# A graph stage run straight instead of in a hardware loop, with ScalarE's copies and TensorE's comparisons moved in the order

## The chip, the core and the metric

The kernel runs on one core of a Trainium2 chip. The metric is the device time of one execution in microseconds (us), of which the median of several is taken. The core has five engines with their own instruction queues: TensorE (PE, with its weight loads as PEld), VectorE (DVE), ScalarE (ACT), GpSimd (POOL) and SyncE (SP, which issues the DMAs here). Each works through its queue in the order in which it was written, and they wait for one another on semaphores.

## The reference, cut to what matters

The whole is a two-layer transformer-like block on x (16 items of 32 tokens by 512). The change touches only its first stage, a graph network on point clouds, one cloud of 512 points with 32 features for each of the 16 items. Four sorted orders (Morton and Hilbert curves) give each point 10 neighbours by each method:

```python
inds_sorted = _sorted_indices(coords.transpose(0, 2, 1))      # 4 methods
inds_list = [_window_inds(s) for s in inds_sorted]            # 10 neighbours each
g1 = _get_graph_features(f0, inds_list, perm1, W_lin1, b_lin1)
h1 = _lrelu(_instance_norm(jnp.einsum('oc,bnkc->bonk', W_conv1, g1), (2, 3)))
feats1 = h1.max(axis=-1)
g2 = _get_graph_features(feats1.transpose(0, 2, 1), inds_list, perm2, W_lin2, b_lin2)
h2 = _lrelu(_instance_norm(jnp.einsum('oc,bnkc->bonk', W_conv2, g2), (2, 3)))
h3 = jnp.einsum('oc,bcn->bon', W_conv3, jnp.concatenate([feats, feats1, h2.max(axis=-1)], axis=1))
return _lrelu(_instance_norm(h3, (2,)))
```

`_get_graph_features` gathers each point's neighbours, takes the differences to the point itself, and does attention over the 10 neighbours in 8 heads of 32 (scores, softmax, weighted sum), then a linear map. The second layer needs the finished first layer of the same item.

## The kernel before

`graph_layers` prepares weights and the ranks of the first four items (`first_ranks`) and then calls `graph_rows`: once with `first=True`, which only gathers the features of item 0, and then in a hardware loop, `nc.Fori(0, LAT // NS)`, of four passes. A pass holds four items (NS = 4): eight *runs*, first layer of the four items (runs 0 to 3), then second layer of the four (runs 4 to 7). Each pass is a block of its own: all engines start it together, end it together, and `release` clears the semaphores and sets a barrier.

A run has six *steps* (k = 0 to 5, `BATCH_U`: five steps of 8 units and one of 3; the run's 43 units cover its points). The engines' loops all go over `steps`, 48 with new work and 6 more in which the pipeline drains. In a step:

- GpSimd, two steps ahead, forms the differences of gathered neighbours (`differences`, L698), SyncE copies them to `apart` (L658);
- TensorE does `scores` (a mask product L956, then L963), `values` (L980), and the `attention` of two steps earlier (L997), which needs the weights that VectorE transposed (`turn_weights`, L1102);
- VectorE does `shift` (maxima and subtraction, L1080 to L1084), the outputs of two steps earlier (`keep_outputs`, L1114 and on), the transpose, and `normalise`;
- ScalarE puts the weights in place (`put_in_place`, L809), does the exponential (L868), in the second layer squares two outputs (`square`, L822, of two steps earlier), and copies the next step's values out of PSUM (`keep_values`, L792).

Once per run come the preparations of the next run. TensorE gathers its features with permutation matrices, in step 1 (`gather_early`) and step 2 (`gather_late`, L889, with the centre copies L915), and swaps them in step 3 (`swap`, L924). ScalarE copies the results out of PSUM banks 2 and 3: `keep_raw` (L770 to L774) after the gather, `keep_sorted` (L780, L783) after the swap. Both stand in `take_over(q)`, which handles the step after the current one. So `keep_raw` stands in ScalarE's queue one step ahead of the TensorE step that it waits for. The finished run's means, variances and features are worked out in steps 1 to 5 of the run after it (`moments`, `average` L1007, `deviations`, `variance`, `normalise_features` L844, `leak_features` L1184). After a second layer there is also `convolve` (24 products, L1022 to L1024) and the normalised row `finish_rows` (L851), stored by SyncE.

First-layer runs also rank the keys of an item of the next pass: 16 *comparisons* (`compare`, two products of 4 and 6 rows by 512 columns at L464 into PSUM bank 2 or 3 in turn), each followed by ScalarE's `take_sign` (L801). A comparison waits for the sign of the one before the last. They stand after `values`: 4 in step 0, 6 in step 4, 6 in step 5. From the ranks GpSimd builds the permutation matrices (`place`, L472, 16 for each item): three or one in each step of runs 0 and 1 for items 2 and 3 of the same pass, and 8 in each second-layer run for items 0 and 1 of the next pass. In the last pass the ranks, the last matrices and the last gather wrap round to items that nobody needs.

Of the kernel before, what the change touches and what calls it, by code (L numbers as in the profile page):

```python
# [416 lines left out]
def graph_layers(nc, g, d):  # L417
    with ExitStack() as st:
# [28 lines left out]
        graph_rows(nc, g, d, w, s, 0, first=True)  # L447
        with nc.Fori(0, LAT // NS) as it:
            graph_rows(nc, g, d, w, s, it)


def load_table(sp, d, table, b, sem):

    for m in range(METHODS):
        sp.dma_start(flat(table[HD * m:HD * m + RK_ROWS]).bitcast(F32),
                     d.ranktab[bass.ds(b * METHODS + m, 1), :].rearrange("a (k n) -> (a k) n", k=RK_ROWS)).then_inc(sem, 16)
# [93 lines left out]
def graph_rows(nc, g, d, w, s, it, first=False):  # L550
# [8 lines left out]
    runs = 2 * NS  # L559
# [3 lines left out]
    rank_at = {0: range(0, 4), 4: range(4, 10), 5: range(10, UNITS)}  # L563
# [4 lines left out]
    def group(r):  # L568

        return r // runs * NS + r % NS  # L570

    def places(r, k):


        if r < 2:
            return [(2 + r, i) for i in range(3 * k, 3 * k + 3 if k < NB - 1 else UNITS)]
        if layer(r):
            x, half = divmod(r - NS, 2)
            return [(x, UNITS // 2 * half + i) for i in (range(2 * k, 2 * k + 2) if k < 2 else (k + 2,))]
        return []  # L580
# [41 lines left out]
    def held(q):  # L622
        return q - NS * NB
# [4 lines left out]
    with nc.Block() as block:  # L628
        @block.sync
        def _(sp):  # L630
            def store_rows(j):
                sp.wait_ge(s.out, j + 1)
                sp.dma_start(d.xatt[bass.ds(it * (NS * TOK) + j * TOK, TOK), :], w.o32[:, :]).then_inc(s.stored, 16)

            def load_features(j):

                tile = 0 if first else (it + j // NT) & (NT - 1)
                for c in range(NCH):
                    sp.dma_start(w.feat0[C_IN * c:C_IN * (c + 1), j % NS, :],
                                 g.xn[C_IN * (j % NT):C_IN * (j % NT + 1), bass.ds(tile, 1), P * c:P * (c + 1)]  # L640
                                 .rearrange("p a n -> p (a n)")).then_inc(s.feat, 16)

            def load_ranks(x):
# [3 lines left out]
                load_table(sp, d, w.rk[:, x % 2], (it * NS + NS + x) & (LAT - 1), table_sem(x))  # L647
# [21 lines left out]
            for step in range(steps):  # L669
                r, k, done = at_step(step)  # L670
                set_apart(step + 2)
                if k == 3 and r + 1 < NS:
                    load_ranks(r + 1)
                if k == 1 and NS + 2 <= r <= runs:
                    store_rows(r - NS - 2)
                    if r == NS + 2:
                        load_features(NS)
            store_rows(NS - 1)
            sp.wait_ge(s.stored, 16 * NS)

        @block.gpsimd
        def _(pool):
# [35 lines left out]
            def split(r):  # L718
# [3 lines left out]
                if layer(r):  # L722
                    pool.wait_ge(s.turned, r % NS + 1)
# [1821 lines left out]
```

## Time and profile before

| | before |
|---|---|
| median of 3 executions | 3575.7 us (3573.66 to 3588.5) |
| profiled execution, its own time | 3581.01 us |
| its span, first to last instruction | 3578.9 us |
| mean granted TensorE clock | 0.829 of 2.4 GHz |
| the four passes of the graph stage | 235.96 to 1890 us of the span |

The span is one execution on the profiler; 2.1 us of the execution's own time lie outside it. A clock of 1.00 is 2.4 GHz and 0.50 is 1.2 GHz; a figure between is a mean of the two over a stretch. A line's "idle before" is the time for which its engine did nothing ahead of it, with what ended that.

### The profile page before, as it was taken

Reading aid. Unit: us, or ns where it says so; the run is one execution under the profiler, and the core shown is the slowest. Engines: PE = TensorE matmul, PEld = TensorE weight load, DVE = VectorE, ACT = ScalarE, POOL = GpSimd, SP = SyncE. Lnnn points to the kernel's source line nnn. Section 1 sums busy time; section 2 is a strip of 40 time slices with the busy share of each in tenths; the row PEclk is TensorE's granted clock in tenths of the full one; section 3 lists DMA queues with packets and bytes.
Section 4 is the critical chain, followed back from the end, with each engine's and each line's share of the span. In section 5 each row is a group of like instructions: output and inputs, shape, how many; then the busy total and the mean of one; then the engine's idle time right before and its main releaser. Section 6 shows DMA issues by size and latency. Waiting matters only on the chain. (4 is left out here: it accounts for less than half of the span.)

```text
span 3578.9 us, 97911 instructions
## 1 busy us (share of the span) xinstructions
PE 2859.4 (80%) x40312; PEld 1706.1 (48%) x40312; DVE 2407.1 (67%) x5131; ACT 1705.4 (48%) x3791; POOL 1636.9 (46%) x2077
## 2 busy tenths in 40 slices
PE   0068987688868989599874797999999999998556
PEld 0034566455644566345653343555555555553343
DVE  6558887588757878487873663777777777762452
ACT  0046666466646666366651343555555555552210
POOL 1038464666539465574640413555565555540000
PEclk6557888688867788777876899999999999999756
DMA  0101111111101111111100301000000000002001
GB/s 25 32 22 43 40 36 28 35 46 37 34 24 42 41 37 35 26 41 38 38 24 32 118 24 50 26 14 27 15 19 23 14 27 15 15 3 94 12 0 31
DMA packets 65746, 114.69 MB, mean 32 GB/s; under 512 B 21163, under 2 KB 29103, under 8 KB 61622
## 3 DMA queue, kind: packets, MB, share of 16 engines
q1 hardware_dynamic: 65270, 108.12, 10.8%
q8 instruction: 326, 5.34, 0.7%
q14 instruction: 150, 1.23, 0.1%
HBM read 50.48 MB, written 6.13 MB: 16 GB/s over the span
## 5 line engine op out<-in xcount | busy, mean ns | idle before, releaser
L698 POOL TENSOR_TENSOR a_x<-a_sorted,a_centre 128x240 f16<-128x240 f32 (+1 forms) x768 | 433.2, 594 | 438.9 <-PE ps L980 405.3
L792 ACT COPY a_values<-ps 128x512 f32<-128x512 f32 (+2 forms) x528 | 283.0, 574 | 260.2 <-PE ps L980 258.2
L472 POOL TENSOR_SCALAR a_perm<-g_targets,a_rank 128x512 bf16<-128x512 f16 x256 | 403.2, 1583 | 0.3
L980 PE MATMUL ps<-a_wnei,a_x 128*32 128x128 f16 (+1 forms) x11008 | 327.4, 273 | 63.6 <-ACT a_values L792 58.8
L1820 POOL TENSOR_SCALAR at_pr<-at_pr,at_sum 128x544 f32<-128x544 f32 x128 | 210.2, 1642 | 334.3 <-DVE at_sum L2019 334.3
L997 PE MATMUL ps<-a_fullT,a_values 128*32 128x32 f32 (+1 forms) x11008 | 297.5, 230 | 67.8 <-DVE a_fullT L1102 64.3
L997 PEld LDWEIGHTS ps<-a_fullT,a_values 128*32 128x32 f32 (+1 forms) x11008 | 275.9, 146 | 126.6 <-DVE a_fullT L1102 73.4
L980 PEld LDWEIGHTS ps<-a_wnei,a_x 128*32 128x32 f16 x11008 | 244.4, 110 | 111.1 <-ACT a_values L792 87.2
L809 ACT ACTIVATE a_full<-a_e,g_own 128x320 f32<-128x320 f32 (+1 forms) x576 | 266.3, 531 | 16.4 <-DVE a_e L1093 14.3
L1080 DVE TENSOR_REDUCE a_e<-ps 128x160 f32<-128x480 f32 (+1 forms) x352 | 211.9, 637 | 79.1 <-PE ps L963 75.8
L1102 DVE STREAM_TRANSPOSE a_fullT<-a_full 128x1024 f32<-128x1024 f32 x192 | 217.8, 1134 | 38.3 <-ACT a_full L809 32.5
L1928 ACT ACTIVATE at_sqf<-ps 128x512 f32<-128x512 f32 x128 | 76.4, 597 | 295.8 <-PE ps L1554 295.8
L464 PE MATMUL ps<-a_rk 4*128 4x512 bf16 (+1 forms) x512 | 198.8, 521 | 16.3 <-ACT ps L801 16.1
L963 PE MATMUL ps<-a_apart,a_x 128*32 128x128 f16 x5504 | 164.6, 249 | 58.2 <-DMA a_apart<-a_x 57.9
L956 PE MATMUL ps<-g_mask,g_identb 128*128 128x512 bf16 x352 | 162.0, 460 | 34.1 <-issue 31.1
L963 PEld LDWEIGHTS ps<-a_apart,a_x 128*32 128x32 f16 x5504 | 92.8, 106 | 172.3 <-issue 102.6
L801 ACT ACTIVATE ps<-ps 128x512 f32<-128x512 f32 x256 | 149.6, 585 | 41.8 <-PE ps L464 38.5
L1993 DVE SCALAR_TENSOR_TENSOR at_kT<-ps,at_kT 128x512 f16<-128x512 f32 x128 | 88.5, 691 | 119.0 <-ACT at_kT L1931 116.8
L1947 ACT ACTIVATE at_V<-ps 128x512 f16<-128x512 f32 x128 | 76.4, 597 | 181.9 <-PE ps L1554 181.9
L1114 DVE SCALAR_TENSOR_TENSOR a_h<-ps,a_scale,a_cterm 128x240 f32<-128x240 f32 (+1 forms) x288 | 125.9, 437 | 49.3 <-PE ps L997 45.6
L1815 POOL TENSOR_TENSOR at_sq<-at_sqf,at_sq 128x512 f16<-128x512 f32 x128 | 148.3, 1159 | 10.6
L1903 PE MATMUL ps<-at_PT,at_V 128*128 128x256 f16 x640 | 120.0, 274 | 30.0 <-issue 29.2
(480 smaller groups left out, 7296.5 us busy)
## 6 DMA issues: line engine op xcount, KB each, us to landing
a_apart<-a_x SPq DMA_DIRECT2D x768, 64.0 KB, 2.0
g_xn<-in_ctxT SPq DMA_DIRECT2D x16, 1024.0 KB, 4.8
pl_wq<-in_wq SPq DMA_DIRECT2D x8, 1024.0 KB, 6.4
po_wo<-in_wo SPq DMA_DIRECT2D x8, 1024.0 KB, 4.8
e_wb<-in_e_wb SPq DMA_DIRECT2D x2, 1024.0 KB
ca_wk<-in_wk SPq DMA_DIRECT2D x1, 2048.0 KB, 12.2
ca_wv<-in_wv SPq DMA_DIRECT2D x1, 2048.0 KB, 16.8
scratch_v_lat<-pl_vout SPq DMA_DIRECT2D x8, 256.0 KB, 2.4
```

The lines of the kernel that those rows point to most:

```text
L464: ins = pe.matmul(out, table[k, 2 + t, P * c:P * (c + 1)], table[k, t, :], start=(t == 0), stop=(t == 1), skip_group_check=True)
L472: eng.tensor_scalar(w.perm[:, x, m, c, :], g.targets[:, :], w.rank[:, x, i:i + 1], None, ALU.is_equal).then_inc(s.perm, 1)
L698: ins = pool.tensor_tensor(custom(x16, HD * U_MAX * h, [[HD, nu], [KNN, 3], [1, KNN]]), custom(window, F_COLS * h + at, [[3, nu], [1, 3], ...
L792: act.copy(w.values[:, q % 3, us[0] * cols:(us[-1] + 1) * cols], g.ps[:, 4 + i % 2, 0:len(us) * cols]).then_inc(s.vkept, 1)
L809: ins = act.mul(custom(w.full[:, :], KNN * a, [[HD, slots(q)], [1, KNN]]), w.e[:, q % 2, 0:slots(q), :], g.own[:, a:a + 1])
L956: pe.matmul(g.ps[:, bank, :], g.identb[:, :], flat(g.mask), start=True, stop=False, skip_group_check=True)
L963: ins = pe.matmul(g.ps[HD * h:HD * (h + 1), bank, at:at + P], w.x16[:, q % 2, h, u, :], custom(w.apart[:, q % 2], (h * U_MAX + u) * HD, [[ ...
L980: ins = pe.matmul(g.ps[HD * h:HD * (h + 1), 4 + i % 2, at:at + cols], w.x16[:, q % 2, h, u, :], w.wnei[l][:, part, h, :], start=(part == 0 ...
L997: ins = pe.matmul(g.ps[row:row + o, 6, at:at + HD], w.values[:, q % 3, slot * o:(slot + 1) * o], w.fullT[:, q % 2, HD * slot:HD * (slot + ...
L1080: dve.tensor_reduce(w.e[:, q % 2, a:b, :], custom(g.ps[:, bank, :], 0, [[HD, b - a], [1, KNN], [KNN, 3]]), AX.X, ALU.max).then_inc(s.packe ...
L1102: dve.transpose(w.fullT[:, q % 2, 0:HD * slots(q)], w.full[:, 0:HD * slots(q)]).then_inc(s.attn, 1)
L1820: pool.tensor_scalar(t.pr[:, j % 2, :], t.pr[:, j % 2, :], t.sum[:, j % 2, 1:2], None, ALU.mult).then_inc(s.prob, 1)
```

## The change

1. **One straight run.** The loop goes; `graph_rows` covers all 32 runs in one block, in the same order. Indices that depended on the loop's register are constants. What belongs to a following item is done only if there is one: no comparisons in the last four first-layer runs, no matrices for items beyond the 16th, no gather after the last run.
2. **ScalarE's copies.** `keep_raw` and `keep_sorted` leave `take_over` and stand in the step itself (k = 2 and 3), after the exponential and `square`, before the next step's `keep_values`.
3. **Comparisons spread.** In each step that has them they are dealt over three turns: after the scores, after the values, after the attention. Steps 4 and 5 have 2, 2, 2; step 0 has 2, 2, 0. ScalarE's signs follow: the first turn's before `keep_values`, the second's after, the third's after the exponential.

```diff
-        graph_rows(nc, g, d, w, s, 0, first=True)
-        with nc.Fori(0, LAT // NS) as it:
-            graph_rows(nc, g, d, w, s, it)
+        graph_rows(nc, g, d, w, s, first=True)
+        graph_rows(nc, g, d, w, s)
...
-    runs = 2 * NS
+    runs = 2 * LAT
...
-    rank_at = {0: range(0, 4), 4: range(4, 10), 5: range(10, UNITS)}
+    rank_at = {0: ((0, 1), (2, 3), ()), 4: ((4, 5), (6, 7), (8, 9)), 5: ((10, 11), (12, 13), (14, 15))}
...
+    def compares(r):
+        return not layer(r) and group(r) + NS < LAT
+    def ranks(r, k, turn):
+        return rank_at[k][turn] if compares(r) and k in rank_at else ()
...
@@ gpsimd
                 if k == 0:
-                    split(r + 1)
-                    if layer(r):
-                        pool.wait_ge(s.gathered, r)
-                        pool.wait_ge(s.ranked, UNITS * ((r - NS) // 2 + 1))
+                    if r + 1 < runs:
+                        split(r + 1)
+                    for n, _ in places(r, k)[:1]:
+                        if n >= NS:
+                            pool.wait_ge(s.gathered, second(n - NS))
+                            pool.wait_ge(s.ranked, UNITS * (n - NS + 1))
@@ scalar, take_over(q)
+                take_signs(q, 0)
                 for n in range(len(pieces(q))):
                     keep_values(q, n)
-                if not layer(r):
-                    for i in rank_at.get(k, ()):
-                        take_sign(r, i)
-                if k == 2:
-                    keep_raw(r + 1)
-                if k == 3:
-                    keep_sorted(r + 1)
+                take_signs(q, 1)
@@ scalar, one step
                     act.activation(flat(e), flat(e), ACT.Exp, scale=INV_SQRT_HD).then_inc(s.exped, 1)
+                    take_signs(step, 2)
                 square(step - 2)
+                if k == 2 and r + 1 < runs:
+                    keep_raw(r + 1)
+                if k == 3 and r + 1 < runs:
+                    keep_sorted(r + 1)
                 take_over(step + 1)
@@ tensor, compare(r, i)
                 if i == 0:
                     pe.wait_ge(table_sem(x), 16 * METHODS * (x // 2 + 1))
+                    if r:
+                        pe.wait_ge(s.sorted, r)
...
@@ tensor, one step
                     scores(step)
+                    compare_some(r, k, 0)
                     values(step)
-                    if not layer(r):
-                        for i in rank_at.get(k, ()):
-                            compare(r, i)
+                    compare_some(r, k, 1)
                 attention(step - 2)
+                if step < NQ:
+                    compare_some(r, k, 2)
```

## Rows read from the trace of the kernel before

**Rows 1.** The profile page, part 1: busy time and share of the span of each engine.

```profile
...
PE 2859.4 (80%) x40312; PEld 1706.1 (48%) x40312; DVE 2407.1 (67%) x5131; ACT 1705.4 (48%) x3791; POOL 1636.9 (46%) x2077
...
```

**Rows 2.** First and last of four passes: length, busy per engine (instructions), granted clock, DMA.

```profile
...
235.96:646.84 410.88, 332.36 (x8093) 219.94 (x8093) 307.31 (x680) 243.37 (x610) 243.63 (x368) 0.81 0.15 36
1475.81:1890.00 414.19, 341.83 (x8092) 225.50 (x8092) 309.20 (x680) 243.17 (x609) 244.09 (x368) 0.78 0.15 36
...
```

**Rows 3.** Second pass by run, its last step, drain and restart last; columns as above.

```profile
...
646.84:699.73 52.89, 40.47 (x916) 21.64 (x916) 30.77 (x52) 27.86 (x68) 46.54 (x65) 0.66 0.19 46
699.73:741.61 41.88, 36.69 (x1015) 20.60 (x1009) 35.21 (x76) 29.19 (x76) 38.96 (x50) 0.83 0.18 43
741.61:783.27 41.66, 38.37 (x1009) 21.47 (x1008) 34.49 (x76) 28.65 (x75) 21.59 (x42) 0.79 0.20 50
783.27:825.67 42.40, 38.38 (x1009) 21.38 (x1008) 34.67 (x76) 28.71 (x75) 17.86 (x37) 0.78 0.17 41
825.67:871.62 45.95, 39.93 (x989) 28.95 (x988) 36.04 (x83) 28.37 (x68) 28.62 (x44) 0.83 0.13 32
871.62:924.59 52.97, 48.01 (x1017) 35.48 (x1015) 43.86 (x101) 32.06 (x81) 30.38 (x46) 0.80 0.15 37
924.59:975.66 51.07, 46.13 (x1017) 34.80 (x1016) 41.76 (x95) 31.53 (x78) 31.29 (x47) 0.83 0.15 36
975.66:1015.22 39.56, 36.92 (x892) 26.96 (x891) 31.62 (x71) 26.17 (x63) 22.11 (x30) 0.87 0.13 32
1015.22:1058.68 43.46, 18.99 (x248) 16.43 (x247) 18.42 (x55) 11.88 (x31) 7.90 (x13) 0.66 0.02 6
...
```

**Rows 4.** TensorE at the second pass's end: start, duration, instruction, idle before.

```profile
...
1015.22 0.38 PE L956 MATMUL ps<-g_mask,g_identb 128*128 128x512 bf16 x1
...
1032.79 1.47 PE L997 MATMUL ps<-a_fullT,a_values 128*64 128x32 f32 x24 [3.99 <-DVE a_fullT L1102]
1037.67 1.02 PE L1007 MATMUL ps<-a_mv,g_avg 128*128 128x1 f32 x4 [3.42 <-DVE a_mv L1145]
...
1058.68 0.61 PE L956 MATMUL ps<-g_mask,g_identb 128*128 128x512 bf16 x1 [10.86 <-issue]
...
```

**Rows 5.** ScalarE in the middle of a second-layer run.

```profile
...
944.39 0.59 ACT L770 COPY a_raw<-ps 128x512 f32<-128x512 f32 x1 [2.81 <-PE ps L889]
...
945.95 1.48 ACT L809 ACTIVATE a_full<-a_e,g_own 128x320 f32<-128x320 f32 x3
...
948.77 1.05 ACT L792 COPY a_values<-ps 128x512 f32<-128x512 f32 x2
...
955.74 0.68 ACT L780 COPY a_sorted<-ps 128x276 f32<-128x276 f32 x2 [4.60 <-PE ps L924]
...
958.55 0.49 ACT L822 ACTIVATE a_squares<-a_h,a_pivot 128x240 bf16<-128x240 f32 x1
...
```

**Rows 6.** VectorE there.

```profile
...
945.82 0.49 DVE L1084 TENSOR_TENSOR a_e<-a_e,a_rmax 128x320 f32<-128x320 f32 x1
...
```

**Rows 7.** TensorE there.

```profile
...
949.39 1.11 PE L980 MATMUL ps<-a_wnei,a_x 128*32 128x256 f16 x32 [1.88 <-ACT a_values L792]
...
```

**Rows 8.** TensorE in the comparisons of a first-layer run.

```profile
...
812.42 1.20 PE L464 MATMUL ps<-a_rk 4*128 4x512 bf16 x4 [1.16 <-ACT ps L801]
...
818.42 5.50 PE L464 MATMUL ps<-a_rk 4*128 4x512 bf16 x12
...
```

**Rows 9.** Two short stretches among those comparisons, columns as in group 2.

```profile
...
811.00:814.40 3.40, 2.06 (x8) 0.33 (x7) 3.33 (x6) 3.25 (x10) 3.24 (x9) 1.00 0.01 2
817.80:821.20 3.40, 3.40 (x35) 1.08 (x24) 3.25 (x7) 1.92 (x6) 2.93 (x6) 0.50 0.12 28
...
```

**Rows 10.** Groups of instructions by line: count, busy us, mean ns, idle.

```profile
...
L472 POOL TENSOR_SCALAR a_perm<-g_targets,a_rank 128x512 bf16<-128x512 f16 x256 | 403.2, 1583 | 0.3
...
L464 PE MATMUL ps<-a_rk 4*128 4x512 bf16 (+1 forms) x512 | 198.8, 521 | 16.3 <-ACT ps L801 16.1
...
L889 PE MATMUL ps<-a_perm,a_parts 128*32 128x512 bf16 x1584 | 100.5, 388 | 3.5 <-POOL a_parts L729 3.4
...
```

More of the change, by code:

```diff
@@ L547, in first_ranks, with graph_rows @@
         release(nc, s)
-def graph_rows(nc, g, d, w, s, it, first=False):
-    runs = 2 * NS
+def graph_rows(nc, g, d, w, s, first=False):
+    runs = 2 * LAT
     NQ = runs * NB
@@ L568, in group, with second @@
     def group(r):
-        return r // runs * NS + r % NS
+        return r // (2 * NS) * NS + r % NS
+    def second(n):
+        return n // NS * 2 * NS + NS + n % NS
+    def compares(r):
+        return not layer(r) and group(r) + NS < LAT
+    def ranks(r, k, turn):
+        return rank_at[k][turn] if compares(r) and k in rank_at else ()
     def places(r, k):
-        if r < 2:
-            return [(2 + r, i) for i in range(3 * k, 3 * k + 3 if k < NB - 1 else UNITS)]
         if layer(r):
-            x, half = divmod(r - NS, 2)
-            return [(x, UNITS // 2 * half + i) for i in (range(2 * k, 2 * k + 2) if k < 2 else (k + 2,))]
-        return []
+            n, half = (group(r) // NS + 1) * NS + r % NS // 2, r % 2
+            some = [UNITS // 2 * half + i for i in (range(2 * k, 2 * k + 2) if k < 2 else (k + 2,))]
+        else:
+            n = group(r) + 2 if r % NS < 2 else LAT
+            some = range(3 * k, 3 * k + 3 if k < NB - 1 else UNITS)
+        return [(n, i) for i in some] if n < LAT else []
     def variances(r):
@@ L671, in _ @@
                 set_apart(step + 2)
[L672 to L679, printed above, removed]
+                if k == 3 and r + 1 < runs and compares(r + 1):
+                    load_ranks(group(r + 1))
+                if k == 1 and 2 <= r <= runs and layer(r - 2):
+                    j = group(r - 2)
+                    store_rows(j)
+                    if j + NS < LAT:
+                        load_features(j + NS)
+            store_rows(LAT - 1)
+            sp.wait_ge(s.stored, 16 * LAT)
         @block.gpsimd
@@ L895, in gather_early @@
                 pe.wait_ge(s.parts, made(r))
-                if r in (2, 3):
-                    pe.wait_ge(s.perm, UNITS * (r - 1))
-                if r == runs:
-                    pe.wait_ge(s.perm, UNITS * 3)
+                if not layer(r) and group(r) >= 2:
+                    pe.wait_ge(s.perm, UNITS * (group(r) - 1))
                 if made(r) > 1:
                     pe.wait_ge(s.sorted, made(r) - 1)
-                if not first and r <= NS:
-                    pe.wait_ge(s.ranked, UNITS * (r - 1) + rank_at[0][-1] + 1)
+                if not first and compares(r - 1):
+                    pe.wait_ge(s.ranked, UNITS * group(r - 1) + rank_at[0][1][-1] + 1)
                 gather_some(r, range(GATHER_EARLY))
@@ L912, in gather_late @@
                     feat = w.feat0[:, x, :]
-                    pe.wait_ge(s.feat, 16 * NCH * (1 if first else NS if r == runs else NS - 1))
+                    pe.wait_ge(s.feat, 16 * NCH * (1 if first else group(r)))
                 for h in range(HEADS):
```

53 lines of the change are left out of this document (29 added, 24 removed).

## The prediction, on record before the kernel was run

> **What bounds the kernel now.** The page's table of engines comes first: TensorE is busy for 80% of the span, VectorE for 67%, and no other engine for half of it [rows 1]. Such shares mix stages, so the next view is the table of stretches. The first of the four passes of the graph stage takes 411 us and the last 414, with TensorE busy for 332 and 342 us [rows 2]; the four together are nearly half of the span. The third view cuts the second pass by run [rows 3]. A quiet first-layer run takes 42.0 us (mean of the third and fourth), a second-layer run 45.95 to 52.97. The last row is the one to stop at: from the last scores of the pass to the first of the next lie 43.46 us, with TensorE busy for 19. The timeline there [rows 4] shows short products with waits between them for VectorE's small chains (3.99, 3.42 us), and at the end 10.86 us in which nothing that the trace can name is waited for: barrier, clearing and restart.
>
> Inside a pass two engines set the pace by turns. TensorE is busy for 38.4 of a 42 us first-layer run, VectorE for 34.6. In second-layer runs it is 46 to 48 against 42 to 44 of 51 to 53. GpSimd matters in two places: in the first run of a pass it is busy for 46.54 of 52.89 us and in the second for 38.96 of 41.88 [rows 3], because it builds matrices there, 1.58 us each [rows 10].
>
> **The seams.** The straight run has three seams fewer. What would stand at a seam is an ordinary step 5 of a second-layer run: the seventh run took 51.07 us and the eighth 39.56 up to its step 5, so that step takes 51.07 - 39.56 = 11.5 us. A seam saves 43.5 - 11.5 = 32 us, three save 96. The work of the drain does not vanish: it goes into the next first-layer run, as the finished run's statistics and its 24 convolution products. Second-layer runs show its price: with a finished second layer behind them they take about 52.0 (52.97, 51.07), with a finished first layer 45.95, so 6.1 us. A quiet first-layer run with it would take 42.0 + 6.1 = 48.1. The first run of a pass takes 52.89 now, part of it refilling, but GpSimd's 46.5 us of work stay in it. I take 50, so 3 us saved at each seam (0 to 5), 9 in all. Seams: **-105** (-94 to -112).
>
> **The last pass.** Four first-layer runs lose 16 comparisons each. Six back to back took 5.50 us, 0.92 each [rows 8], so 14.7 us of TensorE's 38.4 go from a run. VectorE's 34.6 us then bind, with some waits 37. That is 5 us off in the third and fourth run. In the first two GpSimd's matrices remain (46.5 and 39.0 busy), so 4 each. Together **-18** (-6, if VectorE keeps its waits, to -30). The last gather goes: 1584 products, 100.5 us, are 33 gathers, so 3.0 us each [rows 10], and its copies and swap beside it: **-4** (0 to -6). The 32 matrices for nobody are 32 x 1.58 = 51 us of GpSimd, which has time in second-layer runs (30 of 51 us busy), so they are hidden now. What they may cost is VectorE's speed beside them: **-3** (0 to -8).
>
> **The comparisons.** In step 4 they stand behind a queue on ScalarE: `keep_sorted`, weights, exponential, copies of values, and only then the signs. TensorE waits 1.16 us for the first sign, with the attention behind it [rows 8]. Spread, two comparisons run before the values, two before the attention, two after it, and each sign hides behind one of these. Against this stands a new wait: the first comparison of step 4 needs `keep_sorted`, and is now ahead of the values; with the copies moved back as well I expect 0.5 us there. In step 5 the first comparison waits for the ninth's sign, which now stands behind the exponential, with scores done and values queued behind it: about 1 us. The gain in step 5 is that attention and features no longer stand behind six comparisons. I take 2.5 us off in the third and fourth run of a pass, 1 in the second, none in the first, where GpSimd is full: 6 in a pass, three passes with comparisons: **-18**. Bounds: all waits for signs and the finished features gone, 40; or the new waits as long as the old ones cost, and the runs 1.5 us longer, +18.
>
> The clock speaks on this too. In a stretch in which TensorE did little but comparisons the granted clock was 1.00, then it fell, and 3.4 us of comparisons with TensorE busy throughout had 0.50 [rows 9]. So a solid block of these 4-row products did not bring full clock, and mixing them with scores and values can help or spoil the mixture. By the Trainium skill ("TensorE: Matmul & The Clock Gate", Part 1) activity releases the throttle and idle time brings it back. By that rule a busy block should run at full clock; the row disagrees, and the measurement decides. With the page's rule the spread would change the sum by nothing but the waits; by the row it has the two-sided bound above.
>
> **The copies, second layer.** This is where I expect a loss. ScalarE waits 2.81 us for the gather before `keep_raw` at 944.39 and goes on to the weights at 945.95, to the squares after that, and to the values' copies at 948.77 [rows 5]. TensorE waits 1.88 us for these copies [rows 7]. It looks as if the wait for the gather were the cause. But the exponential needs VectorE's subtraction, which ends at 945.82 + 0.49 = 946.31 [rows 6], and the squares need the two outputs that VectorE makes next, an estimated 1 us later, at 947.3. Exponential and squares fill the 1.3 us from the end of the weights (945.95 + 1.48) to 948.77, and the gather's copies take about as much of the 1.56 us from 944.39 to 945.95. Put after the squares, these copies delay those of the values: 947.3 + 1.3 + 1.3 = 949.9 instead of 948.77, 1.1 us later. TensorE's values and the attention, swap and average behind them go with it, and VectorE, which waits for the average. In step 3 `keep_sorted` (begun at 955.74, after a wait of 4.60) goes behind the squares at 958.55, whose outputs VectorE makes only after the average. So the sorted features and step 4's copies come later as well, by about 1.2 us, and part of that falls into waits that are there anyway. I take 1.5 us for each of 16 runs: **+24**. Bounds: nothing, if GpSimd's or VectorE's other waits take it up, to 2.5 us each, +40. The cover that would make it free is VectorE's 8 to 10 idle us per run. In first-layer runs there are no squares, and the move is part of the sum above.
>
> Moved with nothing to pay: the DMAs are the same ones in the same order on SyncE's queue, except the loads for the following items, which no longer wrap; the new waits of GpSimd ahead of its matrices are for gathers and ranks of an earlier pass or run, over by then.
>
> **Sum**: -105 - 18 - 4 - 3 - 18 + 24 = -124 us. The profiled execution took 3581.0 us (span 3578.9), so 3457; the median shown is 5.3 us lower, so **3452 us**.
>
> **Rivals.**
> - *The copies cost nothing and the spread gives double.* For it: ScalarE loses 7.4 us of waits in each run [rows 5], and with its weights earlier VectorE may never stand. Against it: the squares. Time: 3452 - 24 - 18 = 3410.
> - *The spread costs.* The comparisons stand ahead of values and attention, and the clock stays low over longer stretches; each first-layer run with comparisons gets 1.5 us longer. For it: [rows 9]. Against it: TensorE's waits in step 4. Time: 3452 + 36 = 3488, and with the copies at their dearest 3504.
> - *The seams give little.* If the drain's chains, now in the path of the next run, hold it as they hold the drain, only barrier and restart go. Those 10.86 us and a refill of as much give some 20 us a seam: 3452 + 36 + 9 = 3497. With the spread's cost also, 3533. Against it: second-layer runs digest the same chains for 6.1 us.
> - *Slower than before: the clock.* The passes have a mean clock of about 0.79 [rows 2], so 58% of their time at the full level, of 413 us a pass with TensorE busy for 82%. The same mask product takes 0.38 us at one level and 0.61 at the other [rows 4], 1.6 times. Should comparisons among the other products hold the clock at its lower level throughout, each pass pays 0.58 x 413 x 0.82 x 0.6 = 118 us, 470 in all, and the time is 3452 + 470 = 3922. It decides from 124 + 18 us on, at about a third of that: a mean clock near 0.70. Against it: second-layer runs and the last pass have no comparisons.
>
> **Chances.** Forecast as sized (3430 to 3470) 0.42; copies free and spread doubled (about 3385 to 3430) 0.27; spread costs or seams give less (3470 to 3535) 0.26; no change within 0.5% 0.01; slower 0.04. Half a per cent, 18 us, is about what a measurement of this kernel tells from no change. The range that leaves out 2 in 10 is 3395 to 3505; it takes in the terms' bounds but not all at once.
>
> **What the changed kernel's profile would show.** No seam with 10 us of TensorE's idle time released by nothing; eight runs in 365 to 385 us; in the last four first-layer runs no comparisons, and some 37 us each in the last two. Waits of ScalarE before the raw copy near zero, but longer waits of TensorE for the values' copies in step 3 of second-layer runs, and `keep_sorted` behind the squares. In first-layer runs steps 4 and 5 shorter by 2 us together. Wrong would make it: second-layer runs that do not get longer (then VectorE's slack took the delay up), or a mean clock in the passes that moves by more than 0.05.

## The result and the profile after

| | before | after |
|---|---|---|
| median of 4 executions each, same chip | 3577.61 us | 3475.84 us (3467.66 to 3479.76) |
| ratio after to before, 95% interval | | 0.9708 (0.9678 to 0.9737) |
| profiled execution, its own time | 3581.01 us | 3472.44 us |
| its span | 3578.9 us | 3470.5 us |

The kernel became faster by 102 us, against 124 forecast; 3476 us lies inside the range of 3395 to 3505. The profiled spans differ by 108.4 us. Of the bands in the prediction's chances, 3476 us falls in the one from 3470 to 3535, which was given to "spread costs or seams give less" at 0.26, and not in the forecast as sized. Two terms missed, both towards a longer time: the comparisons gave nothing, and the moved copies cost more than was charged. Both stayed inside their bounds, and so the range held.

The page's line of engines after, to be read beside [rows 1]:

```profile
...
PE 2805.6 (81%) x40096; PEld 1697.3 (49%) x40096; DVE 2400.1 (69%) x5131; ACT 1655.4 (48%) x3654; POOL 1593.5 (46%) x2040
...
```

TensorE is busy for 54 us less, VectorE for 7 us less; the other 55 us of the gain are time in which TensorE stood idle before. The second pass by run, and its last step, answer to [rows 3]; columns as there:

```profile
...
631.76:679.89 48.13, 42.63 (x1037) 26.48 (x1036) 38.68 (x86) 31.27 (x83) 44.00 (x55) 0.82 0.15 38
679.89:723.94 44.05, 39.09 (x1010) 21.96 (x1009) 35.50 (x75) 28.72 (x72) 42.15 (x55) 0.77 0.17 42
723.94:766.18 42.24, 39.39 (x1009) 21.83 (x1008) 34.86 (x76) 29.03 (x75) 20.51 (x39) 0.74 0.18 44
766.18:808.55 42.37, 39.45 (x1010) 22.10 (x1008) 34.41 (x76) 28.93 (x75) 18.10 (x37) 0.74 0.17 41
808.55:853.89 45.34, 40.56 (x989) 29.71 (x988) 34.61 (x80) 28.42 (x69) 30.52 (x45) 0.80 0.16 38
853.89:909.62 55.73, 48.72 (x1016) 36.61 (x1015) 43.62 (x101) 32.15 (x81) 28.92 (x45) 0.79 0.14 35
909.62:964.14 54.52, 47.14 (x1016) 36.05 (x1016) 41.43 (x95) 31.44 (x78) 31.40 (x47) 0.81 0.14 34
964.14:1006.03 41.89, 37.04 (x892) 27.19 (x891) 32.15 (x71) 26.20 (x63) 24.63 (x34) 0.88 0.14 33
1006.03:1017.92 11.89, 9.05 (x128) 7.38 (x127) 9.61 (x24) 5.25 (x15) 6.94 (x14) 0.71 0.19 46
...
```

The last row is what stands at the seam now: 11.89 us, an ordinary step 5, for 43.46 with drain and restart before. The first first-layer run fell from 52.89 to 48.13 with the finished second layer in it. The second grew from 41.88 to 44.05 in this pass, the third and fourth did not move (42.24 and 42.37, for 41.66 and 42.40), and the full second-layer runs grew from 52.97 and 51.07 to 55.73 and 54.52. The first-layer runs of the last pass, which have no comparisons:

```profile
...
1401.37:1445.55 44.18, 30.04 (x1004) 22.48 (x1004) 40.72 (x86) 21.40 (x51) 42.27 (x53) 0.88 0.15 36
1445.55:1485.39 39.84, 25.02 (x977) 18.36 (x977) 33.32 (x72) 18.32 (x41) 39.19 (x52) 0.83 0.18 43
1485.39:1525.22 39.83, 27.61 (x977) 20.05 (x976) 35.09 (x76) 19.58 (x45) 24.87 (x45) 0.76 0.20 49
1525.22:1561.14 35.92, 25.46 (x977) 18.07 (x976) 34.15 (x76) 19.00 (x43) 17.64 (x37) 0.83 0.19 46
...
```

They took 53.81, 46.27, 42.87 and 41.63 us before. GpSimd is busy for 42.27 of 44.18 us and 39.19 of 39.84 in the first two; VectorE for 34.15 of 35.92 in the fourth. There the two engines named as the next bounds are the bounds. In the third run VectorE leaves 4.7 of 39.83 us idle, so it bounds that run only in part. For the last two runs some 37 us each were forecast.

Where the second layer lost its time is seen on ScalarE in a run of the second pass, the stretch that answers to [rows 5] (start, duration, instruction, idle before):

```profile
...
931.37 0.47 ACT L880 ACTIVATE a_e<-a_e 128x320 f32<-128x320 f32 x1 [3.39 <-DVE a_e L1107]
932.53 0.49 ACT L840 ACTIVATE a_squares<-a_h,a_pivot 128x240 bf16<-128x240 f32 x1 [0.69 <-DVEq L1152]
...
933.64 0.56 ACT L783 COPY a_raw<-ps 128x512 f32<-128x512 f32 x1
...
934.64 1.09 ACT L805 COPY a_values<-ps 128x512 f32<-128x512 f32 x2
...
944.89 0.49 ACT L840 ACTIVATE a_squares<-a_h,a_pivot 128x240 bf16<-128x240 f32 x1 [5.71 <-DVEq L1152]
...
946.00 0.66 ACT L793 COPY a_sorted<-ps 128x276 f32<-128x276 f32 x2
...
947.07 1.08 ACT L805 COPY a_values<-ps 128x512 f32<-128x512 f32 x2
...
```

The same stretch on VectorE and on TensorE, answering to [rows 6] and [rows 7]:

```profile
...
930.84 0.49 DVE L1107 TENSOR_TENSOR a_e<-a_e,a_rmax 128x320 f32<-128x320 f32 x1
...
943.07 0.16 DVE L1175 COPY a_mean<-ps 128x1 f32<-128x1 f32 x1 [5.10 <-PE ps L1029]
...
```

```profile
...
935.30 1.53 PE L1002 MATMUL ps<-a_wnei,a_x 128*32 128x256 f16 x32 [2.75 <-ACT a_values L805]
...
947.72 1.11 PE L1002 MATMUL ps<-a_wnei,a_x 128*32 128x256 f16 x32 [2.57 <-ACT a_values L805]
...
```

ScalarE no longer waits for the gather. It waits for VectorE's subtraction (which ends at 931.33), then for the outputs to square (0.69 us), and only then copies the gather and the values. TensorE's wait for these grew from 1.88 to 2.75 us. One step later `keep_sorted` stands behind squares whose input VectorE makes after the average: ScalarE idles for 5.71 us, VectorE for 5.10 before it takes up the average (3.71 in this run before), and TensorE has a second wait of 2.57 us where it had none before. TensorE's line before:

```profile
...
958.49 3.27 PE L980 MATMUL ps<-a_wnei,a_x 128*32 128x256 f16 x64
...
```

The waits are only a part of it. This step 3 takes two lengths, by TensorE's clock. Here it is in the seventh run of the first and of the second pass, before and then after (between VectorE's first reductions of the scores; length, busy by engine, clock):

```profile
...
543.20:551.65 8.45, 6.49 (x196) 5.08 (x193) 6.79 (x18) 5.68 (x15) 2.75 (x5) 1.00 0.14 33
950.69:961.65 10.96, 10.96 (x196) 7.96 (x192) 6.79 (x19) 5.76 (x15) 2.74 (x5) 0.53 0.10 25
...
```

```profile
...
548.80:560.53 11.73, 10.84 (x198) 7.93 (x194) 6.92 (x18) 5.96 (x16) 3.04 (x5) 0.55 0.10 25
935.71:948.07 12.36, 9.79 (x206) 7.64 (x198) 6.80 (x18) 6.06 (x16) 3.09 (x5) 0.72 0.10 24
...
```

With the same 196 products TensorE was busy for 6.49 us at full clock and for 10.96 us near the lower one. Of the six such steps in the sixth and seventh runs of the first three passes, two had full clock before and none after.

In the first layer, TensorE's comparisons of a quiet run, answering to [rows 8]:

```profile
...
768.38 1.88 PE L463 MATMUL ps<-a_rk 4*128 4x512 bf16 x4
770.20 1.90 PE L1002 MATMUL ps<-a_wnei,a_x 128*32 128x128 f16 x64
772.02 1.88 PE L463 MATMUL ps<-a_rk 4*128 4x512 bf16 x4
...
794.02 1.03 PE L463 MATMUL ps<-a_rk 4*128 4x512 bf16 x4 [0.52 <-ACT a_sorted L793]
...
801.07 1.88 PE L463 MATMUL ps<-a_rk 4*128 4x512 bf16 x4 [0.50 <-ACT ps L814]
...
```

In step 4 the wait of 1.16 us has become one of 0.52 for the sorted features, as foreseen. In step 0 each comparison takes 0.94 us (1.88 for two), and the whole step ran at the lower clock. The stretches of step 0 and of step 5 after, and then step 0 before (length, busy by engine, clock):

```profile
...
766.18:776.12 9.94, 9.94 (x183) 5.49 (x182) 5.08 (x12) 5.97 (x18) 3.68 (x8) 0.50 0.11 28
799.54:808.55 9.01, 8.51 (x116) 3.25 (x116) 7.17 (x18) 7.21 (x20) 4.21 (x10) 0.50 0.16 38
...
```

```profile
...
783.27:791.69 8.42, 8.02 (x184) 4.93 (x182) 6.27 (x15) 5.80 (x17) 4.06 (x9) 0.70 0.05 12
...
```

Step 0 after is the row to remember: TensorE busy for 9.94 of 9.94 us, at 0.50, and so in all six quiet runs. Before, a part of this step ran at full clock in five of the six (8.15 to 8.41 us, at 0.70 or 0.71). In the sixth, with its comparisons in one block as in the others, it did not:

```profile
...
1198.57:1208.44 9.87, 9.87 (x183) 5.46 (x182) 6.27 (x15) 6.04 (x17) 4.21 (x9) 0.50 0.11 26
...
```

So at the same clock the spread costs this step next to nothing (9.94 us for 9.87). What it lost is the stretch at full clock.

### The profile page after: what moved, and what is told of

It is laid out like the page before. It is cut to its first block and busy times, and to the rows that moved or that the text cites. A ratio compares the mean times of both kernels' runs of the same rounds, so it can differ in the third digit from the quotient of the medians.

```text
span 3470.5 us, 96883 instructions
## 1 busy us (share of the span) xinstructions
PE 2805.6 (81%) x40096; PEld 1697.3 (49%) x40096; DVE 2400.1 (69%) x5131; ACT 1655.4 (48%) x3654; POOL 1593.5 (46%) x2040
## 5 line engine op out<-in xcount | busy, mean ns | idle before, releaser
L471 POOL TENSOR_SCALAR a_perm<-g_targets,a_rank 128x512 bf16<-128x512 f16 x224 | 354.3, 1590 | 0.1
L1125 DVE STREAM_TRANSPOSE a_fullT<-a_full 128x1024 f32<-128x1024 f32 x192 | 217.8, 1134 | 10.1 <-ACT a_full L827 3.8
L840 ACT ACTIVATE a_squares<-a_h,a_pivot 128x240 bf16<-128x240 f32 x192 | 90.8, 473 | 172.0 <-DVEq L1152 168.9
L463 PE MATMUL ps<-a_rk 4*128 4x512 bf16 (+1 forms) x384 | 151.3, 533 | 12.9 <-ACT ps L814 7.4
L814 ACT ACTIVATE ps<-ps 128x512 f32<-128x512 f32 x192 | 112.2, 585 | 84.1 <-PE ps L463 83.5
```

Of the source, the lines that this page charges most:

```text
L463: ins = pe.matmul(out, table[k, 2 + t, P * c:P * (c + 1)], table[k, t, :], start=(t == 0), stop=(t == 1), skip_group_check=True)
L471: eng.tensor_scalar(w.perm[:, x, m, c, :], g.targets[:, :], w.rank[:, x, i:i + 1], None, ALU.is_equal).then_inc(s.perm, 1)
L1125: dve.transpose(w.fullT[:, q % 2, 0:HD * slots(q)], w.full[:, 0:HD * slots(q)]).then_inc(s.attn, 1)
```

## The experiments

All are versions of the changed kernel unless said otherwise, timed against the kernel before in the same call. For the lengths of runs I take the start of VectorE's first reduction of the scores in each step, since all kernels have 352 of these in the trace; they differ from lengths between TensorE's products, above all at seams and between neighbouring steps. Clocks of steps below are means over these same stretches, from one profiled execution of each kernel. "Quiet" are the third and fourth first-layer runs, "full" the second and third second-layer runs, both of the first three passes.

| kernel | median us | ratio (95% interval) | first layer, quiet | its step 0 | second layer, first | second layer, full |
|---|---|---|---|---|---|---|
| before | 3582.0 | 1 | 42.3 | 7.5 | 46.8 | 50.0 |
| after | 3475.8 | 0.9708 (0.9678 to 0.9737) | 42.4 | 10.1 | 47.1 | 53.7 |
| straight_only | 3446.5 | 0.9621 (0.9599 to 0.9643) | 43.8 | 8.5 | 46.2 | 49.3 |
| copies_early | 3445.0 | 0.9629 (0.9609 to 0.9649) | 42.8 | 10.0 | 47.0 | 50.1 |
| comparisons_block | 3467.2 | 0.9677 (0.9648 to 0.9705) | 41.8 | 7.5 | 45.7 | 53.5 |
| copies_before_squares | 3428.8 | 0.9576 (0.9558 to 0.9594) | 43.2 | 10.1 | 43.8 | 50.1 |
| loop_kept | 3634.4 | 1.0158 (1.0125 to 1.0191) | 43.3 | 10.0 | 47.0 | 53.5 |
| last_comparisons_kept | 3503.2 | 0.9801 (0.9767 to 0.9835) | 42.7 | 10.1 | 46.0 | 53.3 |
| before_squares_block | 3419.9 | 0.9558 (0.9529 to 0.9588) | 42.5 | 7.9 | 42.5 | 49.2 |
| before_squares_step0 | 3427.9 | 0.9591 (0.9561 to 0.9621) | 43.0 | 9.4 | 44.1 | 49.2 |
| no_step0_comparisons | 3453.8 | 0.9644 (0.9617 to 0.9672) | 44.3 | 5.8 | 42.7 | 48.8 |
| block_again | 3413.3 | 0.9539 (0.9516 to 0.9561) | 42.3 | 7.8 | 42.6 | 48.5 |
| spread_again | 3432.7 | 0.9580 (0.9559 to 0.9601) | 43.7 | 10.1 | 44.2 | 48.8 |
| squares_last | 3396.6 | 0.9485 (0.9472 to 0.9498) | 42.3 | 7.8 | 42.4 | 47.1 |

**straight_only.** The comparisons and ScalarE's copies as before; only the straight run is left.

```diff
-    rank_at = {0: ((0, 1), (2, 3), ()), 4: ((4, 5), (6, 7), (8, 9)), 5: ((10, 11), (12, 13), (14, 15))}
+    rank_at = {0: ((), (0, 1, 2, 3), ()), 4: ((), (4, 5, 6, 7, 8, 9), ()), 5: ((), (10, 11, 12, 13, 14, 15), ())}
@@ scalar, take_over
                 take_signs(q, 1)
+                r, k = divmod(q, NB)
+                if k == 2 and r + 1 < runs: keep_raw(r + 1)
+                if k == 3 and r + 1 < runs: keep_sorted(r + 1)
@@ scalar, one step
-                if k == 2 and r + 1 < runs: keep_raw(r + 1)
-                if k == 3 and r + 1 < runs: keep_sorted(r + 1)
```

> Only the straight run and what it drops; ScalarE's copies one step early and the comparisons in a block after the values, as before the change. Theory A (the moved copies cost the second layer about 29 us in its 16 runs, and copies and spread together give the first layer 1 us): 3476 - 29 + 1 = 3448 us, second-layer runs back at 51 to 53 us, first-layer runs at 42.4. Rival B (the second layer got longer because runs now follow one another without a seam): 3476 us, second-layer runs stay at 54 to 56.

Measured 3446.5 us, as theory A has it: the straight run alone is worth 0.0379 of 3582, 136 us (128 to 144). The full second-layer runs are back at 49.3 us, so they did not grow because runs now follow one another. The first layer, expected at 42.4, did get 1.4 us a run longer than in the loop. Of that 1.0 is step 0: with the order of before it ran at 0.50 to 0.53 for 8.8 us in five of the six quiet runs, and for 7.2 us at 0.75 in one. What TensorE waited for, and ScalarE, from 240 to 1400 us of its span (total, times, longest):

```profile
...
PE ps L1003 <- ACT a_values L805: 49.4, 53, 2.2
...
```

```profile
...
ACT a_sorted L793 <- PE ps L940: 63.4, 24, 4.9
ACT a_squares L840 <- DVEq L1153: 56.7, 47, 3.2
ACT a_raw L783 <- PE ps L907: 56.6, 25, 3.0
...
```

The same in the changed kernel:

```profile
...
PE ps L1002 <- ACT a_values L805: 54.2, 54, 2.8
...
```

```profile
...
ACT a_squares L840 <- DVEq L1152: 128.5, 70, 6.0
...
ACT a_sorted L793 <- PE ps L939: 1.0, 2, 0.6
...
```

ScalarE's 120 us of waits for gather and swap are gone, and 72 us more of waiting before the squares have come. TensorE, for whom it counts, waits only 5 us longer for values, in the longer pieces. The changed kernel took 29 us more, so there must be another part. In step 3 of the full second-layer runs the clock was 0.98 or more in five of six here, with lengths of 8.5 to 8.7 us, and 11.0 us at 0.53 in the sixth; in the changed kernel it was 0.55 to 0.73 in all six (11.7 to 12.6 us).

**copies_early.** Only the second and third hunk of that diff: copies early, comparisons spread.

> The changed kernel with ScalarE's two copies back one step early; comparisons stay spread. Theory A: the second layer gives back its 29 us; in the first layer the signs of the spread turns queue behind the wait for the gather and the swap, so the spread loses there, some 1 us a run in 12 runs: 3476 - 29 + 12 = 3459 us. Rival C (first layer gains nothing from the moved copies): 3447 us. Rival B: 3476.

Measured 3445.0, 15 us under theory A and at rival C. Against straight_only the spread changes nothing (0.9629 and 0.9621). The expected 12 us of signs behind the wait for gather and swap are not seen: in the quiet runs the spread takes 1.1 us off step 4 and 1.5 off step 5, and puts 1.4 on step 0, a gain of 1.0 us in all with the small changes of the other steps.

**comparisons_block.** Only the first hunk: comparisons in a block, copies moved.

> The changed kernel with the comparisons back in one block after the values; copies stay moved. Theory A: the spread gained about 1.3 us in step 4 and lost 1.6 in step 0 of each quiet first-layer run through the lower clock, so block and spread are even within 12 x 0.5 us: 3470 to 3482 us, step 0 back from 9.94 to 8.3 us with a full-clock stretch in it. Rival D (the spread hides the signs and is worth 2 us a run, the moved copies ate it): 3500 us. Rival E (the lower clock dominates): 3455.

Measured 3467.2, 3 us below theory A's band. Step 0 is back at 7.5 us and its clock at 0.71 (mean over the quiet runs; 0.54 after). Against straight_only it has only the moved copies: they cost 0.0056, 20 us, made up of a dearer second layer (53.5 for 49.3) and a first layer that gains 2.0 us a run, 1.0 of it in step 0, where only one of the six quiet runs stayed at 0.50. At nearly the same clock the cost in the second layer is small. Step 3 took 9.3 us at 0.95 and 11.7 at 0.56, for 8.5 at full clock and 11.0 at 0.53 in straight_only. Step 4 took 7.9 us at 1.00 and 10.7 at 0.50, for 7.3 and 9.4 to 9.6. The lines of step 3, first straight_only, then comparisons_block:

```profile
...
494.87:505.82 10.95, 10.57 (x197) 8.02 (x198) 6.84 (x18) 5.90 (x16) 2.79 (x5) 0.53 0.11 26
924.00:932.46 8.46, 6.33 (x196) 5.09 (x193) 6.80 (x19) 5.69 (x15) 2.74 (x5) 0.99 0.14 35
...
```

```profile
...
488.09:499.78 11.69, 10.42 (x197) 7.88 (x194) 6.93 (x19) 5.97 (x16) 3.03 (x5) 0.56 0.10 26
1317.26:1326.59 9.33, 6.59 (x197) 5.29 (x194) 6.93 (x18) 5.97 (x16) 3.02 (x5) 0.95 0.13 31
...
```

So the moved copies cost about 1.3 to 2.1 us a run at nearly the same clock, an estimate from these pairs. The rest of the 4.2 us goes with the clock: over a full run, for the same products, TensorE was busy for 41.5 us in straight_only and 45.1 here, and idle for 7.7 and 8.4.

**copies_before_squares.** The copies stay in the step, but ahead of `square`.

```diff
-                square(step - 2)
                 if k == 2 and r + 1 < runs:
                     keep_raw(r + 1)
                 if k == 3 and r + 1 < runs:
                     keep_sorted(r + 1)
+                square(step - 2)
                 take_over(step + 1)
```

> The changed kernel with the two copies after the exponential but ahead of the squares instead of behind them. Theory A (the squares, which wait for VectorE's outputs behind the average, are what holds the copy of the sorted features and step 4's values): second-layer step 4 falls from 9.8 to about 8 us and step 3 by 0.5: some 2 us a run, 12 full runs: 3476 - 24 = 3452. Rival F (any place behind the exponential costs the same): 3476.

Measured 3428.8 us, 47 below the changed kernel and 23 below theory A. Step 4 of the full second-layer runs fell from 9.3 to 7.4 us, step 3 from 12.2 to 10.5, and all four first second-layer runs are 3 us shorter, which I had left out. So the place behind the squares, not the place in the step, was what cost. The place in the step is even a gain: with the copies ahead of the squares the kernel is 19 us faster than copies_early (0.9576 for 0.9629), and in blocks 23 us faster than straight_only (0.9558 for 0.9621). TensorE's wait for values and ScalarE's waits, same stretch:

```profile
...
PE ps L1002 <- ACT a_values L805: 34.1, 48, 2.0
...
```

```profile
...
ACT a_squares L840 <- DVEq L1152: 60.3, 60, 2.6
...
ACT a_sorted L793 <- PE ps L939: 17.0, 13, 2.5
...
```

The wait before the squares fell from 128.5 to 60.3 us, and TensorE's for values from 54.2 to 34.1.

**loop_kept.** The kernel before, with the loop, but with the moved copies and the spread comparisons (parts 2 and 3 of the change, and `r < runs` for the copies). Cut to what matters, against the changed kernel:

```diff
-        graph_rows(nc, g, d, w, s, first=True)
-        graph_rows(nc, g, d, w, s)
+        graph_rows(nc, g, d, w, s, 0, first=True)
+        with nc.Fori(0, LAT // NS) as it:
+            graph_rows(nc, g, d, w, s, it)
```

> The kernel before with the moved copies and the spread comparisons, but the hardware loop of four passes kept. Theory A (the straight run and what it drops are worth 136 us, the moved copies with the spread cost some 30): 3582 + 30 = 3612 us, slower than before, with second-layer runs at 53 to 56 us. Rival B (the copies cost only where runs follow without a seam): 3582.

Measured 3634.4, slower than before by 53 us (ratio 1.0125 to 1.0191). Theory A has the sign and the second-layer runs (53.5 us); the size is 22 us over it. Its second pass, from first scores to first scores:

```profile
...
664.49:1096.70 432.21, 359.19 (x8092) 236.05 (x8092) 306.39 (x680) 245.64 (x610) 245.67 (x370) 0.74 0.14 34
...
```

That is for 411.84 us before. So with these two parts in place the straight run is worth 159 us (with an interval of about 16 either way), and without them 136. The second first-layer runs are longer here (48.6 us, 44.5 before). Why they are, was not followed up.

**last_comparisons_kept.** The last four first-layer runs keep their comparisons, of tables that wrap round.

```diff
     def compares(r):
-        return not layer(r) and group(r) + NS < LAT
+        return not layer(r)
@@ sync
-                load_table(sp, d, w.rk[:, x % 2], NS + x, table_sem(x))
+                load_table(sp, d, w.rk[:, x % 2], (NS + x) % LAT, table_sem(x))
```

> The changed kernel, but the last four first-layer runs still rank 16 keys each, of the tables of items that nobody needs. Theory A (the prediction's term for the last pass, 18 us): 3476 + 18 = 3494 us and first-layer runs of the last pass at 42 to 48 us. Rival G (TensorE's 59 us of comparisons all count): 3520 or more. Rival H (VectorE keeps its waits): 3482.

Measured 3503.2: by the ratios 0.0093 slower than the changed kernel, 33 us with an interval of about 16 either way. In the profile the last pass is 22 us longer. The 18 us of the prediction is at the lower edge; rival H (6 us) is out, and rival G (44 us or more) is within the interval of the times, though not with the 22 us of the profile.

**before_squares_block and before_squares_step0.** copies_before_squares with all comparisons in blocks, and with a block in step 0 only.

```diff
 # before_squares_block
-    rank_at = {0: ((0, 1), (2, 3), ()), 4: ((4, 5), (6, 7), (8, 9)), 5: ((10, 11), (12, 13), (14, 15))}
+    rank_at = {0: ((), (0, 1, 2, 3), ()), 4: ((), (4, 5, 6, 7, 8, 9), ()), 5: ((), (10, 11, 12, 13, 14, 15), ())}
 # before_squares_step0
+    rank_at = {0: ((), (0, 1, 2, 3), ()), 4: ((4, 5), (6, 7), (8, 9)), 5: ((10, 11), (12, 13), (14, 15))}
```

> Copies ahead of the squares and the comparisons in one block. Theory A (block and spread differ by 10 us when the copies stand in the step, through step 0 at the lower clock): 3429 - 10 = 3419 us, step 0 of quiet first-layer runs near 7.5 us instead of 10.1. Rival I (the two changes interact through the phase of the clock): 3429 or more.

Measured 3419.9, at theory A, though the ratios of block and spread (0.9558, 0.9576) overlap. Step 0 of the quiet runs took 7.9 us.

> As before_squares, but the four comparisons of step 0 in one block after the values; those of steps 4 and 5 stay spread. Theory A (spreading costs 2.5 us in step 0 and gains 1.5 in steps 4 and 5): better than both, 3429 - 12 x 2.5 = 3399 us. Rival J (what step 0 gives back is lost by a lower clock in step 1): 3429.

Measured 3427.9; theory A's 3399 has fallen. Step 0 stayed at 9.4 us although its comparisons are in a block again; its mean clock is 0.57, for 0.62 with all in blocks and 0.54 with all spread. By TensorE's own lines, four of the six quiet runs spent it at 0.50 (9.87 us) and two at 0.70 or 0.71 (8.3 us); with all in blocks it was three and three. Whether that is the work of step 5 ahead of it or chance, six runs of one execution don't tell. What spreading takes off steps 4 and 5 (1.0 us here) is more than given back in step 0 (1.5).

**no_step0_comparisons.** Copies ahead of the squares; 8 comparisons in step 4, 8 in step 5, none in step 0.

```diff
-    rank_at = {0: ((0, 1), (2, 3), ()), 4: ((4, 5), (6, 7), (8, 9)), 5: ((10, 11), (12, 13), (14, 15))}
+    rank_at = {4: ((), (0, 1, 2, 3, 4, 5, 6, 7), ()), 5: ((), (8, 9, 10, 11, 12, 13, 14, 15), ())}
```

TensorE's waits for the two PSUM banks move with them: the first comparison now waits for the sorted features, and the gather for all 16 signs of the run before.

> Copies ahead of the squares, comparisons in blocks, but none in step 0: 8 in step 4 and 8 in step 5. Theory K (comparisons among step 0's products hold its clock down; without them it is at full clock and each of the four costs the same 0.9 us elsewhere): step 0 falls from 7.5 to below 5 us at a clock above 0.8, steps 4 and 5 grow by 1.8 each, 12 x 0 to 1.5 us gained against before_squares_block: 3402 to 3420 us. Rival L (the clock in step 0 is low from step 5's block and stays so): step 0 near 6 us at 0.5 to 0.6, total 3430.

One quiet run, step 0 and then steps 4 and 5 together (by VectorE's reductions; length, busy, clock):

```profile
...
771.55:777.11 5.56, 5.00 (x225) 4.37 (x214) 5.32 (x12) 3.37 (x9) 4.50 (x10) 0.76 0.13 30
796.10:815.72 19.62, 18.41 (x258) 6.96 (x258) 10.83 (x27) 13.84 (x39) 4.23 (x11) 0.51 0.12 28
...
```

The clock part of theory K held: without comparisons step 0 has a mean clock of 0.92 over the quiet runs (1.00 in four, 0.76 in two, one of which is shown), though it takes 5.8 us and not below 5. Its forecast of the time failed, 3453.8 us: steps 4 and 5 now take 9.8 and 9.6 us, both at 0.51, 2.4 and 1.8 more than in before_squares_block, and the runs in which GpSimd builds matrices grew by 2 to 5 us. Packing the comparisons into steps 4 and 5 moved the lower clock there and gained nothing.

**block_again and spread_again.** The pair before_squares_block and copies_before_squares with five rounds in one call.

> before_squares_block once more, with 5 rounds and on the same chip as spread_again. Both theories of the spread: block is faster than spread by 6 us (ratio 0.9558 against 0.9576 so far), or they are even within 4 us.

> copies_before_squares once more, the pair to block_again: 6 us above it if the lower clock of step 0 outweighs the hidden signs, level with it if they cancel.

0.9539 and 0.9580: the spread costs 0.0041, 15 us, with an interval of about 11 either way. A gain is out, and "even within 4 us" is at the edge of the interval; the first pair of the same two kernels gave 6 us.

**squares_last.** Blocks, and the squares behind everything else of ScalarE's step.

```diff
                 if k == 3 and r + 1 < runs:
                     keep_sorted(r + 1)
                 take_over(step + 1)
+                square(step - 2)
```

> Comparisons in blocks, and the squares moved behind both the feature copies and the copies of the next step's values. Theory M (the squares are what stands ahead of the values' copies, and TensorE's 1.9 us wait in step 3 of second-layer runs is theirs): step 3 falls from 9.7 to about 8.5 us, 12 full second-layer runs: 3415 - 15 = 3400 us. Rival N (VectorE's outputs wait for the squares of the step before, and the later squares hold it instead): 3415 us or more.

Measured 3396.6 us, ratio 0.9485: the time of theory M, and the fastest of all. Step 3 fell from 9.4 (block_again) to 7.5 us, more than expected. A part of that is the clock: in block_again two of the six full runs spent the step at 0.53 and 0.59 (10.9 and 11.7 us) and four at full clock (8.3 to 8.5); here all six had full clock. At full clock the gain is 1.0 us, near theory M's 1.2.

```profile
...
896.94:904.41 7.47, 6.80 (x202) 5.24 (x200) 6.83 (x18) 6.42 (x17) 3.26 (x5) 1.00 0.16 40
...
```

Steps 0 and 1 grew by 0.5 and 0.8, where VectorE now and then waits for the squares. TensorE's wait for values from 240 to 1400 us:

```profile
...
PE ps L1002 <- ACT a_values L805: 24.9, 59, 1.4
...
```

It was 35.1 us in block_again, 49.4 in straight_only and 54.2 after.

## Why the prediction was right, and where not

*The seams* (-105). In the profiles the three seams' last steps fell from 129.8 us to 35.0, 95 us, and the first first-layer runs of the second and third pass by 4.8 and 3.7 us, at 48, which is the 48.1 worked out from the price of a finished second layer and below the 50 that I took. With some 4 us more for the first run of the last pass, an estimate from those two, that makes 107 us. The way of costing it, ordinary step in place of the seam and the drain's work by what other runs pay for it, is borne out, and by straight_only as a whole: seams, last pass, gather and matrices were to give 130, and gave 136. The second and third eight runs took 386.2 and 383.5 us after, where 365 to 385 stood in the prediction: they carry the two terms that missed.

*The last pass* (-18, -4, -3). The comparisons' absence is worth about 21 us in the profile, 33 (17 to 49) by the run that kept them. The eighth second-layer run lost 5.0 us with the last gather. Its second and third second-layer runs grew by 2 us together where those of the other passes grew by 7.3 on average, so the missing matrices gave some 5.

*The copies, second layer* (+24). The sign, the place and the two steps are as forecast: a longer wait for values in step 3, a new one in step 4 behind the squares. The size is 34 us in the profile, an estimate: each pair of full runs +7.3 us in four passes, the eighth runs up to their step 5 another +3.1 in three, and the first second-layer runs 1.1 us shorter. Those lose 3.8 us in step 3, which I had not foreseen, and pay up to 3.1 in step 4. I had taken 1.5 us of the 2.3 for each run, on the thought that other waits would take up the rest; the full runs paid 3.7. For the waits alone 1.5 us was about right: of the 3.7 us TensorE was idle for 1.7 more (7.3 us for 5.6) and busy for 1.9 more with the same products (46.4 for 44.5), and at nearly the same clock the two steps cost 1.3 to 2.1 us (comparisons_block against straight_only). What the sum left out is the clock of these two steps. Step 3 had full clock in two of six full runs before, in five in straight_only, in none after and in all six in squares_last, and it takes 2.5 to 3 us longer without it. The longer waits and the lower clock came together, and no run tells whether one brings the other. By the experiments the moved copies cost 20 us with comparisons in a block and 28 with them spread, their small gain in the first layer included.

*The comparisons* (-18). This is the step that failed: with the copies' effect in the first layer it gave 1 us instead of 18, and alone nothing (copies_early) to 15 us of cost (spread_again against block_again). The waits went as foreseen, and steps 4 and 5 together became 2.5 us shorter in the quiet runs. But step 0 became 2.6 us longer, and that step has no term of its own in the sum; I had left the clock at the two ends of a bound. In step 0 two comparisons now stand between scores and values, and where before part of the step mostly ran at full clock, the whole of it has 0.50. The Trainium skill ("TensorE: Matmul & The Clock Gate", Part 1) lets activity release the throttle; a TensorE busy for 9.94 of 9.94 us at 0.50 shows that being busy is not enough here. That the spread did it is not shown beyond doubt: with the comparisons in one block the step was at 0.50 throughout in one of six quiet runs before, but in five of six in straight_only and in three in before_squares_block. With the spread it was so in every quiet run. Without comparisons (no_step0_comparisons) the clock of that step is 0.92, but neighbouring steps changed too.

*The rivals.* "Copies cost nothing" fell with straight_only. "The spread costs" is the nearest to what happened, at 3488 for 3476 measured. Its reason holds in part: it had the first-layer runs 1.5 us longer, and the quiet ones are as long as before (42.4 for 42.3), 0.6 longer than with blocks (41.8). The rival about the seams fell at once with the row of 11.89 us. The clock as a reason to be slower does exist, in step 0 of the first layer and in steps 3 and 4 of the second. The prediction held against it that second-layer runs have no comparisons; their step 3 was near the lower clock all the same. The mean clock of a pass hides this: that of the first pass went from 0.81 to 0.77 and of the later ones up.

## What to carry to other kernels

Cost a pipeline's seam by the ordinary step that would stand in its place, and the drained work by what it costs runs that already carry it; that held here within a few us of 130. Before an instruction is moved off its wait, ask what it will stand behind in the new place: ScalarE lost 120 us of waiting and the kernel 20 to 28 us, because the next wait, for the squares' input, came before copies that TensorE needed. Read the granted clock of a step beside its waits, run by run: TensorE's waits for values grew by 5 us only, and most of what the second layer lost against straight_only was the same work at a lower clock. The same look showed the way on: with the work that nobody waits for put last, the kernel took 3396.6 us, 0.9485 of the time before.

## What the runs showed of the hardware

TensorE fully busy can stay at 1.2 GHz. Step 0 after had a granted clock of 0.50 with no idle time at all, and [rows 9] show the same of the comparisons before. It happens without comparisons too: step 3 of a second-layer run before was busy for 10.96 of 10.96 us at 0.53.

The same step of the same kernel takes two lengths, by the clock that it gets. Step 3 of a full second-layer run before took 8.4 or 8.6 us at 1.00 and 11.0 to 11.5 at 0.53 to 0.55. Step 0 of a quiet run took 8.15 to 8.41 us at 0.70 or 0.71 and 9.87 at 0.50. Which length a run gets varies even within one kernel: step 3 was near the lower clock in three of six full runs in before_squares_block and in two of six in block_again, which are the same kernel. One such step more among six is 0.4 us a run in the table, so differences of that size between two kernels may be this and no more.

In step 0 the clock also went with where the comparisons were. With four in one block it had some full clock in one to five of six quiet runs, by kernel; with two groups dealt among the denser products it had none, in 18 of 18 quiet runs of after, loop_kept and last_comparisons_kept; with no comparisons the mean was 0.92. Each comparison cost 0.94 us at 0.50. That the comparisons themselves lower the clock fits step 0, but no run held everything else of the step fixed, and it doesn't explain step 3 of the second layer.
